# Cross-attention and a sine feed-forward on one core: the loop over groups of four tiles, and the same steps written out

## The edit

The loop goes on every engine: the steps -2 to 33 are all straight code, and every wait has a constant count. The increments of the semaphore `passed`, on which nothing waits, go too. The work of a step, its order and its buffers are the same.

```diff
 class Tile:
-    def __init__(self, turn, c):
-        self.turn, self.c = turn, c
-        self.static = isinstance(turn, int)
+    def __init__(self, c):
+        self.c = c
...
     def chunk(self):
-        return self.turn + self.c // NB
-
-    def count(self, per, n):
-
-        return self.turn * (NB * per) + (self.c * per + n)
+        return self.c // NB
 
 def wait(eng, sem, tile, per, n):
-    if not tile.static:
-        eng.wait_ge(sem, tile.count(per, n))
-    elif tile.c * per + n > 0:
+    if tile.c * per + n > 0:
         eng.wait_ge(sem, min(tile.c * per + n, NT * per))
...
-def steps(eng, step):
-    for c in range(FIRST, LOOP_FIRST):
-        step(Tile(0, c))
-    with eng.Fori(0, LOOP_TURNS) as turn:
-        for c in range(LOOP_FIRST, LOOP_FIRST + NB):
-            step(Tile(turn, c))
-    for c in range(LOOP_FIRST + NB * LOOP_TURNS, LAST + 1):
-        step(Tile(0, c))
+def steps(step):
+    for c in range(FIRST, LAST + 1):
+        step(Tile(c))
...
                     wait(sp, result_ready, done, SUB, SUB)
-                    sp.sem_inc(passed, 1)
...
                     wait(sp, q_hi, new, 2, 2)
-                    sp.sem_inc(passed, 1)
...
                     wait(sp, q_ready, new, 2, 2)
-                    sp.sem_inc(passed, 1)
...
                         act.wait_ge(out_stored[done.batch], 16 * (done.chunk + 1))
-                        act.sem_inc(passed, 1)
...
                     wait(dve, done, tile, SUB, SUB)
-                    dve.sem_inc(passed, 1)
```

More of the change, by code:

```diff
@@ L66 @@
 FIRST = -2
-LOOP_FIRST = 2
-LOOP_TURNS = 7
 LAST = NT + 1
 class Tile:
-    def __init__(self, turn, c):
-        self.turn, self.c = turn, c
-        self.static = isinstance(turn, int)
+    def __init__(self, c):
+        self.c = c
     def __add__(self, n):
-        return Tile(self.turn, self.c + n)
+        return Tile(self.c + n)
     @property
     def exists(self):
-        return not self.static or 0 <= self.c < NT
+        return 0 <= self.c < NT
     @property
@@ L91, in chunk @@
     def chunk(self):
-        return self.turn + self.c // NB
-    def count(self, per, n):
-        return self.turn * (NB * per) + (self.c * per + n)
+        return self.c // NB
 def wait(eng, sem, tile, per, n):
-    if not tile.static:
-        eng.wait_ge(sem, tile.count(per, n))
-    elif tile.c * per + n > 0:
+    if tile.c * per + n > 0:
         eng.wait_ge(sem, min(tile.c * per + n, NT * per))
 def is_step(s, c):
-    return s.static and s.c == c
+    return s.c == c
 def starts_early(tile):
-    return not (tile.static and tile.c == 0)
+    return tile.c != 0
 def loaded_early(tile):
-    return tile.static and 0 <= tile.c <= 2
-def steps(eng, step):
-    for c in range(FIRST, LOOP_FIRST):
-        step(Tile(0, c))
-    with eng.Fori(0, LOOP_TURNS) as turn:
-        for c in range(LOOP_FIRST, LOOP_FIRST + NB):
-            step(Tile(turn, c))
-    for c in range(LOOP_FIRST + NB * LOOP_TURNS, LAST + 1):
-        step(Tile(0, c))
+    return 0 <= tile.c <= 2
+def steps(step):
+    for c in range(FIRST, LAST + 1):
+        step(Tile(c))
 def xattn_ffn(nc, x, ctx_768, w_q, b_q, w_k, b_k, w_v, b_v, w_o, b_o, theta, phi, theta_noise, phi_noise, out):
@@ L203, in xattn_ffn @@
         consts_made = sem("consts_made")
-        passed = sem("passed")
         ident_zero = sem("ident_zero")
@@ L375, in step @@
                                  negmax[:].bitcast(F32)).then_inc(negmax_loaded, 16)
-            steps(sp, step)
+            steps(step)
             for b in range(NB):
@@ L465, in step @@
                         reduce_angle(c, sq_imag)
-            steps(pool, step)
+            steps(step)
         @block.scalar
@@ L643, in step @@
                     act.preload_act_table_set(EXP_LN_SET)
-            steps(act, step)
+            steps(step)
         @block.vector
@@ L856, in step @@
                     reduce_angle(5)
-            steps(dve, step)
+            steps(step)
         @block.tensor
@@ L1059, in step @@
                     transposes(1, TR2_BANK, tr2_mm)
-            steps(pe, step)
+            steps(step)
 _INS = ["x", "ctx_768", "L0_xattn_w_q", "L0_xattn_b_q", "L0_xattn_w_k", "L0_xattn_b_k", "L0_xattn_w_v",
```

## The computation

```python
x = x + xattn(layernorm(x), ctx_768, w_q, b_q, w_k, b_k, w_v, b_v, w_o, b_o)
# xattn: q = x@w_q+b_q; k, v from the context; 16 heads of 32;
#        softmax(q k^T / sqrt(32)) @ v, then @ w_o + b_o
x = x + ffn(layernorm(x), theta, phi, theta_noise, phi_noise)
# ffn: real = x @ cos(theta+theta_noise); imag = x @ sin(phi+phi_noise)
#      sqrt(real*real + imag*imag)
```

## The kernel as it stood

| what | value |
|---|---|
| time, median of 3 runs (lowest, highest) | 1190.7 us (1189.0, 1193.1) |
| profiled execution, span from its first to its last instruction | 1184.3 us |
| instructions executed in the profile | 21609 |
| TensorE (PE) busy, share of the span, matmuls | 1105.9 us, 93%, 7292 |
| VectorE (DVE) busy | 828.1 us, 70% |
| ScalarE (ACT) busy | 646.2 us, 55% |
| GpSimd (POOL) busy | 285.8 us, 24% |
| mean granted TensorE clock, share of full speed | 0.976 |
| chain that ended last | PE 76%, DVE 15%, issue 3%, ACT 3%, DMA 2%, POOL 1% |

### Profiler output for the unedited kernel

The page is one execution under the profiler, slowest core; times in us unless marked ns, Lnnn a source line. Parts: engine busy times, 40 slices in busy tenths (PEclk is TensorE's granted clock), DMA queues, the critical chain, the costliest instruction groups (busy, mean ns, idle before and its releaser), DMA issues.

```text
span 1184.3 us, 21609 instructions
## 1 busy us (share of the span) xinstructions
PE 1105.9 (93%) x7292; PEld 858.9 (73%) x7292; DVE 828.1 (70%) x1714; ACT 646.2 (55%) x1178; POOL 285.8 (24%) x304
## 2 busy tenths in 40 slices
PE   4787999998999899999999989999999999999997
PEld 2465777776777777776777767777677767777775
DVE  6896767775776767675777767777677757777753
ACT  4365555555655455664555566555466635556642
POOL 6492122211212212221221222122022212112211
PEclk8888999999999999999999999999999999999999
DMA  6941233331133333123333312333321233332210
GB/s 223 244 104 29 52 90 90 90 91 55 51 77 90 92 91 87 57 55 74 90 90 90 89 36 59 91 90 91 91 71 54 57 92 90 90 89 73 57 51 38
DMA packets 35568, 98.26 MB, mean 83 GB/s; under 512 B 9344, under 2 KB 10368, under 8 KB 35072
## 3 DMA queue, kind: packets, MB, share of 16 engines
q1 hardware_dynamic: 30992, 80.51, 25.5%
q10 hardware_dynamic: 4464, 16.25, 4.9%
HBM read 25.96 MB, written 16.78 MB: 36 GB/s over the span
## 4 chain that ended last, share of the span: by engine, by line
PE 76%; DVE 15%; issue 3%; ACT 3%; DMA 2%; POOL 1%; SPq 0%; POOLq 0%; ACTq 0%; DVEq 0%
PE gen L866 51%; PE values_sums L916 9%; PE scores L906 6%; DVE att_t L751 5%; PE gen L984 5%; PE scores L967 2%; PE values_sums L967 2%; DVE att L760 2%; DVE att_t L747 2%; DVE rden L764 2%; DVE att L768 1%; ACT rden L521 1%; ACT rden L516 1%; DMA xres<-in_x_dram 1%; DMA kstack<-att_t 1%
## 5 line engine op out<-in xcount | busy, mean ns | idle before, releaser
L529 ACT ACTIVATE squares<-gen 128x512 f32<-128x512 f32 x128 | 76.5, 599 | 342.6 <-PE gen L866 339.2
L866 PE MATMUL gen<-wo,att_t 128*128 128x512 f32 x768 | 192.6, 399 | 18.9 <-DVE att_t L751 18.9
L866 PEld LDWEIGHTS gen<-xt,wq 128*128 128x128 f32 x1536 | 185.4, 189 | 27.5 <-issue 27.5
L866 PE MATMUL gen<-xt,wq 128*128 128x256 f32 x1536 | 198.8, 285 | 0.0
L866 PE MATMUL gen<-wsin,xt 128*128 128x512 f32 x768 | 196.4, 399 | 0.0
L866 PE MATMUL gen<-wcos,xt 128*128 128x512 f32 x768 | 189.9, 396 | 2.5 <-DVE xt L738 1.7
L437 POOL TENSOR_TENSOR xres<-xres,squares 128x512 f32<-128x512 f32 x62 | 83.8, 1373 | 415.0 <-ACT squares L578 415.0
L866 PEld LDWEIGHTS gen<-wo,att_t 128*128 128x128 f32 x768 | 141.9, 188 | 56.9 <-DVE att_t L751 16.4
L866 PEld LDWEIGHTS gen<-wcos,xt 128*128 128x128 f32 x768 | 144.0, 188 | 38.2 <-DVE xt L738 2.0
L866 PEld LDWEIGHTS gen<-wsin,xt 128*128 128x128 f32 x768 | 140.1, 188 | 30.1
L511 ACT ACTIVATE probs<-scores 128x512 f32<-128x512 f32 x256 | 139.0, 599 | 35.4 <-PE scores L906 35.1
(11 more groups left out here) (107 smaller groups left out, 1478.1 us busy)
## 6 DMA issues: line engine op xcount, KB each, us to landing
qstack<-qt SPq DMA_DIRECT2D x384, 128.0 KB, 4.4
xres<-in_x_dram ACTq DMA_DIRECT2D x31, 512.0 KB, 4.7
out_dram<-xres SPq DMA_DIRECT2D x31, 512.0 KB, 2.8
kstack<-att_t SPq DMA_DIRECT2D x8, 256.0 KB, 8.2
probs<-in_L_xattn_w_q_dram SPq DMA_DIRECT2D x1, 1024.0 KB, 5.5
probs<-in_L_xattn_w_o_dram SPq DMA_DIRECT2D x1, 1024.0 KB, 5.2
kstack<-xt SPq DMA_DIRECT2D x4, 256.0 KB, 9.9
probs<-in_ctx_dram SPq DMA_DIRECT2D x1, 768.0 KB, 4.6
```

Of the source, the lines that this page charges most:

```text
L529: act.activation(sq_imag if u % 2 else sq_real[:, u // 2], gen[:, FFN_BANK[u], :], ACT.Square).then_inc(sq_done, 1)
L866: last = pe.matmul(out_, left(a, f), right(b, f), start=(f == 0 and n == 0), stop=(f == FT - 1 and n == 2))
```

## A guess before measuring

TensorE was taken to bound the kernel, busy 93% of the span with 76% of the chain of waits. Removing the turns takes 26 us from 1190.7, giving 1164.7, said as 1165 us; range 1159 to 1177.

## Timing with the edit

Run time went down by 2.4%.

| what | before | after |
|---|---|---|
| time, median (lowest to highest), 4 runs each | 1189.85 us (1188.11 to 1193.1) | 1161.73 us (1160.73 to 1162.43) |
| ratio, 95% interval | | 0.9762 (0.974 to 0.9785) |
| span of the profiled execution | 1184.3 us | 1160.5 us (time of that run 1162.34 us) |
| instructions executed | 21609 | 19757 |
| TensorE busy, share of the span | 1105.9 us, 93% | 1096.6 us, 94% |

The change saves 28.1 us. So the place to compare is the stretch behind that marker.

A forecast was written before the change was run, and what follows sets the result against it.

The forecast's parts named there:

- steps of 38.17 us at a turn's end: Feed-forward markers across a loop turn's end: 38.17 us against 33.71 us inside, so a turn costs 4.46 us.
- 26.6 us from six turns: Stretch 127.94 to 1132.12 us: 29 steps took 1004.2 us, not 977.6; six jumps back cost the difference, with small change.
- these matmuls slow: Scores and values behind TensorE's 2.47 us idle at a turn: slow, making up the rest of the turn's 4.46 us.
- straight code fetches no more: Instruction queues, 1.15 MB and 0.34 MB before: every turn is taken as fetched anew, so straight code adds no fetching.
- Its rival: Straight code runs out of fetched instructions every second step: fourteen stalls of 4.46 us, about 1226 us; chance of slower 0.03.
- the term for the register arithmetic: DVE chain before the output projection: dropping register arithmetic and extra semaphore increments may give back a microsecond or two.
- TensorE's work per step stays: TensorE's work in each step: unchanged by dropping register arithmetic and extra semaphore increments.

## Looking back

### Why the prediction was right, and 3 us short

The main cause of the measured 28.1 us: in a loop of seven turns TensorE, which is on the path that sets the end, stood at each jump back. The six stops were 2.47 to 3.04 us, 15.8 us in all, and a packet of the instruction queue q8 started within 0.1 us of the beginning of each. That TensorE waited there for the instructions at the jump's target is what the variants bear out: a hint that names the jump took the stop away at five jumps of six, and one jump in place of six left one stop. Behind five of the six TensorE then ran at a lower granted clock, 0.65 or 0.66 over the next 4.9 us. So six steps of 33.72 us became steps of 36.7 to 38.7 us, 26.0 us in all, and straight code has none of them. Another 3.5 us go with the looped form of TensorE's stream, which has 17 register instructions for wait counts in a plain step where straight code has none. These 29.5 us are of the stretch between the first and the last marker; the medians moved by 28.1 us.

Point by point:

- The prediction read steps of 38.17 us at a turn's end against 33.71 us inside, and held that the excess is instructions late after the jump, with no data and no other engine in it. Right. With the loop kept and a hint ahead of each jump, the step at a turn's end was 33.88 to 34.04 us in five of six turns; the sixth, with the old gap, was 39.71 us. With two turns in place of seven there was one long step, and the kernel took 1168.53 us against 1191.41 us. The jumps point the same way. TensorE's taken jumps last 3.28 to 3.85 us before and 0.44 to 0.63 us where the hint worked, and the one that was not taken lasted 83 ns before; ScalarE's next instruction comes 2.45 to 2.59 us after its jumps before and 0.16 to 0.17 us after them with the hint. So the taking of a jump was by itself a small part of the 3.28 to 3.85 us.
- It counted 26.6 us from six turns, small change included. They measured 26.0 us: 15.8 us standing, and 10.2 us behind the stops, where the granted clock is the main reason. At the stop at 411.37 us the scores and values behind it took 1.8 us longer than inside a turn, at a clock of 0.65 (1.00 ahead of the gap); at the one stop with the clock still at 1.00 behind it the step was 36.67 us, against 38.17 to 38.68 us for the other five. The prediction called these matmuls slow and didn't say why.
- It said that straight code fetches no more. Right: 1.24 MB against 1.49 MB, and no step of after is over 33.86 us behind the first marker. Its rival, that straight code itself runs out of fetched instructions at every second step and takes about 1226 us, is out.
- The step that was mis-sized is the term for the register arithmetic: "a microsecond or two" on VectorE's way to the output projection, and left out of the sum. It measured 3.5 us (29 steps at 0.12 us), and it lies in TensorE's own stream: with TensorE alone written out, while VectorE kept its register arithmetic and its extra increments, a plain step took 33.60 us; with TensorE alone looping it took 33.76 us. So the prediction's "TensorE's work per step stays" is the step that left it out. Two places in the traces go with it. TensorE's waits for VectorE's last attention part, ahead of the output projection, went from 18.9 to 16.8 us in 30 waits (16.0 us with TensorE alone written out, 18.4 us with it alone looping). And the weight loads and matmuls of the transposes stood idle with "issue" as the reason (us, times) before the change so:

```profile
  issue: 8.2, 30
```

  and after it so:

```profile
  issue: 0.5, 2
```

  With TensorE alone written out they were 0.5 us in 2 times as after, with TensorE alone looping 10.9 us in 31 times. Weight loads run beside matmuls (before, from 406.00 to 411.00 us, 4.17 us of them within 5.00 us of matmuls), so only a part of that idle time is time of the program. The term is about as large as the 3.3 us by which 1165 us was too high, but the two don't match exactly: 29.5 us off the median of 1189.85 us would have given 1160.3 us, and 1161.73 us was measured. The 1.4 us between lie outside the stretch between the markers, where the starts of the profiled executions differ by up to 6 us, and stay unexplained.
- It took the jumps of the other engines for free. In the kernel before they were: with TensorE alone looping the time stayed at 1193.62 us. But ScalarE's were hidden, not absent: with TensorE alone written out the kernel took 1173.5 us, 11.8 us more than with all five, since TensorE then waited for ScalarE's late exponentials. VectorE's next instruction came 0.27 to 0.30 us after its jumps in both kernels, GpSimd's and SyncE's 0.12 to 0.14 us, so those three had little to hide. The prediction came out right because the change takes the jumps from all engines at once.

What stays open: why the hint missed a turn, why the runs with it spread from 1174.5 to 1187.3 us, why VectorE doesn't stand at a jump where ScalarE does, and why the clock stayed up behind one of the six stops.

### What to carry to other kernels

Look for steps that come at an even distance except at a loop's end, and for "issue" ahead of the first instruction of a turn: here a jump cost 4.3 us with the slow matmuls behind it, and the six together 2.2% of the time. If the code can't be written out in full, make the turns longer: two turns of twelve steps in place of seven of four saved 22.9 us. Write out every engine that stands at its jump and feeds the chain: here ScalarE's stall came to light when TensorE's was gone. Time from each engine's jump to its next instruction shows which ones those are.

### What the runs showed of the hardware that was not expected

- The lower clock behind a short stop: after 2.47 us without a matmul the granted clock averaged 0.65 over the next 4.9 us, a mix of 1.00 and 0.50, and in the turn that the hint missed it was 0.50 over 6.0 us after a stop of 2.87 us. The slow matmuls cost nearly as much as the stop (1.8 us) or more (39.71 us less 33.71 less 2.87 leaves 3.1 us). It doesn't always fall: after one stop of 2.50 us it stayed at 1.00, and that step was 1.5 us shorter than the next shortest of the six.
- Two engines of five stand at the same loop's jump: TensorE 2.47 to 3.04 us and ScalarE 2.45 to 2.59 us, but VectorE 0.27 to 0.30 us, GpSimd and SyncE 0.12 to 0.14 us. With turns three times as long VectorE stood too, 3.06 us.
- Counts held in registers are not free on a busy TensorE, where they are 17 register instructions a step: 33.76 us for a plain step with TensorE alone in the loop, 33.60 us with TensorE alone written out.
- The stalls of two engines at the same point did not add here: TensorE's six alone cost all of the loss (1193.62 us against before's 1191.41), and those of the other four, ScalarE's in the main, cost 11.8 us alone (1173.5 us against 1161.73) and nothing beside TensorE's.
